# Projecting queries, keys and values of the first batch inside the last step of the phase before, with a shorter order of first loads

### Which function is being tuned?

```python
p = silu(ctx @ pre_w1) @ pre_w2                       # ctx (16, 64, 96)
h = concatenate([p, x], axis=1)                       # (16, 320, 128)
for l in range(4):
    xi, z = split(rmsnorm(h, norm_w[l]) @ in_proj_w[l].T)   # 256 channels each
    xi = silu(conv(xi, conv_w[l], taps=4) + conv_b[l])
    dt, B, C = split(xi @ x_proj_w[l].T)              # 8, 16 and 16 columns
    dt = softplus(dt @ dt_proj_w[l].T + dt_proj_b[l])
    s[t] = exp(dt * A) * s[t-1] + dt * B * xi         # 256 channels x 16 states
    y = (sum_over_states(s * C) + xi * D) * silu(z)
    h = h + y @ out_proj_w[l].T
x = rmsnorm(h, final_norm_w)[:, 64:]
n = ln(x, g1, b1)
x = attention(n @ Wq1, n @ Wk1, n @ Wv1) @ Wo1 + bo1 + x    # 16 heads of 64
x = attention(ln(x, g2, b2) @ Wq2, ctx @ Wk2, ctx @ Wv2) @ Wo2 + bo2 + x
x = geglu(ln(x, g3, b3)) + x
```

### Which lines change?

Four things change together.

- In the last step of the first phase the norms of batch 0 are computed earlier, the shift into XN is moved from VectorE to ScalarE (`fin_out`), and TensorE projects queries, keys and values of batch 0 between the reductions (`project`), through the two banks that the front of a step uses otherwise. ScalarE evicts all twelve units (`heads_out`). They are written over the input projection and convolution weights, whose buffer now belongs to both phases (`big`).
- The second phase begins with the scores of batch 0. The norm statistics of batch 1 stand in heads 0 and 1, and its projections in heads 3 to 13, with two banks in turn where there was one.
- The first loads: only batch 0 of x and only the convolution half of the first layer's `ip` stand ahead of the first convolution weights; the other halves and `A` follow later, and the exponential of `A` comes after the front of step 0.
- VectorE, and not ScalarE, copies the prepended tokens into H, and two matmuls that only kept TensorE busy (`keep_busy`) are left out of the last step.

```diff
+def heads_of_first(big):
+    n = INNER * S // P
+    return (big[:, 0:n].rearrange("p (a s) -> p a s", s=S), big[:, n:2 * n].rearrange("p (a s) -> p a s", s=S),
+            big[:, 2 * n:3 * n].rearrange("p (t e) -> p t e", e=INNER))
+def mamba_phase(nc, H, X, XN, vec, eye, ones, ctxT, wq, wk, wv, big, dram):
...
-        ip = sb("ip", [P, L, 2 * DI])
-        cw = sb("cw", [P, L, DC, DI])
+        ip = big[:, 0:L * 2 * DI].rearrange("p (l e) -> p l e", e=2 * DI)
+        cw = big[:, L * 2 * DI:].rearrange("p (l k e) -> p l k e", k=DC, e=DI)
+        q0, k0, v0 = heads_of_first(big)
...
         def _(sp):
             for dst, src in ((w1, dram["pre_w1"]), (ctxT[:], dram["ctxT"]), (w2, dram["pre_w2"])):
                 sp.dma_start(dst, src).then_inc(pre_in, 16)
-            sp.dma_start(H[:, :, SC:T], dram["xT"]).then_inc(x_in, 16)
-            for dst, src in ((ones[:], dram["ones"]), (ch[:], dram["ch"]), (A[:], dram["al"])):
+            sp.dma_start(H[:, 0, SC:T], dram["xT"][:, 0]).then_inc(x_in[0], 16)
+            for dst, src in ((ones[:], dram["ones"]), (ch[:], dram["ch"])):
                 sp.dma_start(dst, src).then_inc(small_in, 16)
+            sp.dma_start(ip[:, 0, 0:DI], dram["ip"][0][:, 0:DI]).then_inc(front_in[0], 16)
+            sp.dma_start(cw[:, 0], dram["cw"](0)).then_inc(front_in[0], 16)
+            sp.dma_start(ip[:, 0, DI:], dram["ip"][0][:, DI:]).then_inc(z_in, 16)
...
-            front_weights(0)
             proj_weights(0)
+            sp.dma_start(A[:], dram["al"]).then_inc(a_in, 16)
+            sp.dma_start(H[:, 1, SC:T], dram["xT"][:, 1]).then_inc(x_in[1], 16)
             sp.dma_start(eye[:], dram["eye"]).then_inc(eye_in, 16)
...
         def _(act):
             act.wait_ge(pre_mm, 1)
             nc.scalar.activation(pre, psP[0][:, 0:B * SC], ACT.Silu).then_inc(pre_act, 1)
-            act.wait_ge(pre_mm, 2)
-            nc.scalar.activation(H[:, :, 0:SC], psP[1][:, 0:B * SC].rearrange("p (b t) -> p b t", t=SC),
-                                 ACT.Copy).then_inc(pre_act, 1)
             nc.scalar.preload_act_table_set("natural_log_exp_and_others")
-            act.wait_ge(consts_set, 1)
-            act.wait_ge(small_in, 16 * 3)
-            nc.scalar.activation(A[:], A[:], ACT.Exp).then_inc(a_exp, 1)
-            act.wait_ge(a_exp, 1)
-            nc.scalar.activation(A[:], A[:], ACT.Copy, scale=-1.0).then_inc(a_ready, 1)
+            def decay_rates():
+                act.wait_ge(a_in, 16)
+                nc.scalar.activation(A[:], A[:], ACT.Exp).then_inc(a_exp, 1)
+                act.wait_ge(a_exp, 1)
+                nc.scalar.activation(A[:], A[:], ACT.Copy, scale=-1.0).then_inc(a_ready, 1)
...
                 if j == 0:
-                    act.wait_ge(h_updated, STEPS - 1)
+                    act.wait_ge(out_done, STEPS - 1)
                 else:
                     act.wait_ge(fin_xc, 1)
-                nc.scalar.activation(fsq, fxc if j else H[:, fb, SC:T], ACT.Square).then_inc(fin_sq, 1)
+                nc.scalar.activation(fsq, fxc if j else psP[1][:, SC:T], ACT.Square).then_inc(fin_sq, 1)
+            def fin_out():
+                act.wait_ge(fin_scaled, 1)
+                nc.scalar.activation(XN[:, fb], fxc, ACT.Identity, bias=vec[:, V_B:V_B + 1]).then_inc(fin_xn, 1)
+            def heads_out(n):
+                act.wait_ge(heads_done, n + 1)
+                src = psP[n % 2][:]
+                if n < 4:
+                    nc.scalar.activation(q0[:, 2 * n:2 * n + 2, :].rearrange("p a s -> p (a s)"), src, ACT.Copy,
+                                         scale=QSCALE).then_inc(heads_evac, 1)
+                elif n < 8:
+                    nc.scalar.activation(k0[:, 2 * n - 8:2 * n - 6, :].rearrange("p a s -> p (a s)"), src,
+                                         ACT.Copy).then_inc(heads_evac, 1)
+                else:
+                    nc.scalar.activation(v0[:, (n - 8) // 2, n % 2 * BANK:(n % 2 + 1) * BANK], src,
+                                         ACT.Copy).then_inc(heads_evac, 1)
             def fin_deviation(j):
...
             square(0)
             rstd(0)
             front_out(0)
+            decay_rates()
+            act.wait_ge(a_ready, 1)
             decay(0, 0)
             drive_input(0, 0)
             decay(0, 1)
-            for U in range(STEPS):
+            for U in range(STEPS - 1):
                 f = U + 1
                 for i in (3, 5, 6, 2, 7, 8, 9):
                     decay(U, i)
-                if f < STEPS:
-                    square(f)
-                    if U > 0:
-                        residual(U - 1)
-                    rstd(f)
+                square(f)
+                if U > 0:
+                    residual(U - 1)
+                rstd(f)
                 decay(U, 4)
                 drive_input(U, 1)
-                if f < STEPS:
-                    front_out(f)
-                else:
-                    residual(U - 1)
-                    fin_square(0)
-                    fin_deviation(0)
-                    fin_square(1)
-                    fin_deviation(1)
+                front_out(f)
                 decay(U, 10)
                 decay(U, 11)
-                if f < STEPS:
-                    drive_input(f, 0)
-                    decay(f, 0)
-                    decay(f, 1)
+                drive_input(f, 0)
+                decay(f, 0)
+                decay(f, 1)
+            for i in (3, 5, 6, 2, 7):
+                decay(STEPS - 1, i)
+            fin_square(0)
+            residual(STEPS - 2)
+            decay(STEPS - 1, 8)
+            fin_deviation(0)
+            decay(STEPS - 1, 4)
+            drive_input(STEPS - 1, 1)
+            decay(STEPS - 1, 9)
+            fin_square(1)
+            fin_deviation(1)
+            decay(STEPS - 1, 11)
+            fin_out()
+            for n in range(4):
+                heads_out(n)
+            decay(STEPS - 1, 10)
+            for n in range(4, NQKV):
+                heads_out(n)
             residual(STEPS - 1)
         @block.vector
...
                 dve.wait_ge(fin_rs, 2)
                 nc.vector.scalar_tensor_tensor(fxc, fxc, vec[:, V_G:V_G + 1], frs, ALU.mult,
                                                ALU.mult).then_inc(fin_scaled, 1)
-                dve.wait_ge(fin_scaled, 1)
-                nc.vector.tensor_scalar(XN[:, fb], fxc, vec[:, V_B:V_B + 1], None, ALU.add)
-            dve.wait_ge(small_in, 16 * 3)
+            dve.wait_ge(pre_mm, 2)
+            nc.vector.tensor_copy(H[:, :, 0:SC], psP[1][:, 0:B * SC].rearrange("p (b t) -> p b t", t=SC)
+                                  ).then_inc(pre_act, 1)
+            dve.wait_ge(small_in, 16 * 2)
             dve.wait_ge(front_in[0], 16 * 2)
...
                     normalise(f)
+                else:
+                    fin_norm()
                 drive(U, 5)
                 scan(U, 4)
                 if f == STEPS:
-                    fin_norm()
+                    fin_centre()
                 scan(U, 5)
                 drive(U, 6)
+                drive(U, 7)
                 if f == STEPS:
-                    fin_centre()
-                drive(U, 7)
+                    fin_scale()
                 scan(U, 6)
                 scan(U, 7)
                 if f == STEPS:
                     gate(U, 0)
-                    fin_scale()
                 drive(U, 8)
                 drive(U, 9)
...
+                if f == 0:
+                    pe.wait_ge(z_in, 16)
                 nc.tensor.matmul(bank[:, t0:T], ip[:, f // B, DI + h * P:DI + (h + 1) * P], xn[:, DC - 1 + t0:],
                                  start=True, stop=True).then_inc(proj_done, 1)
...
-                        pe.wait_ge(fin_ln, 2)
+                        pe.wait_ge(heads_evac, NQKV)
                     nc.tensor.matmul(psP[1][:, t0:T], eye[:], seq(U)[:, t0:], start=True, stop=False)
                 pe.wait_ge(g_ready, U * NH + h + 1)
...
+            def project(n):
+                if n < 2:
+                    pe.wait_ge(fin_xn, 1)
+                else:
+                    pe.wait_ge(heads_evac, n - 1)
+                if n < 8:
+                    w = (wq, wk)[n // 4]
+                    for i in range(2):
+                        c = (n % 4 * 2 + i) * P
+                        last = nc.tensor.matmul(psP[n % 2][:, i * S:(i + 1) * S], w[:, c:c + P], XN[:, fb],
+                                                start=True, stop=True)
+                else:
+                    t, half = (n - 8) // 2, n % 2
+                    last = nc.tensor.matmul(psP[n % 2][:], XN[:, fb, t * P:(t + 1) * P],
+                                            wv[:, half * BANK:(half + 1) * BANK], start=True, stop=True)
+                last.then_inc(heads_done, 1)
...
                     out_proj(U - 1, 0)
-                    keep_busy(2)
+                    if f < STEPS:
+                        keep_busy(2)
                     out_proj(U - 1, 1)
                 if f < STEPS:
```

(144 more changed lines are left out.)

29 lines of the change are left out of this document (9 added, 20 removed).

### What does the profiler show before the change?

The page is one execution under the profiler, slowest core; times in us unless marked ns, Lnnn a source line. Parts: engine busy times, 40 slices in busy tenths (PEclk is TensorE's granted clock), DMA queues, the critical chain, the costliest instruction groups (busy, mean ns, idle before and its releaser), DMA issues. The chain is left out here.

```text
span 466.0 us, 5305 instructions; the slowest of 8 cores (458.7 to 466.0 us)
## 1 busy us (share of the span) xinstructions
PE 403.3 (87%) x1656; PEld 263.9 (57%) x1656; DVE 351.4 (75%) x380; ACT 268.9 (58%) x624; POOL 297.3 (64%) x192
## 2 busy tenths in 40 slices
PE   7704999999999999999999866598999899998786
PEld 3303565565566566556666744474655666666475
DVE  0139999999999999999999989635566445667724
ACT  4478398586695784894894851143534423635324
POOL 0258999899999999999997985501334223332110
PEclk9955999999999999999999899799999879999989
DMA  6499195394685870951953910060000000000000
GB/s 139 137 193 273 17 280 174 88 287 164 178 241 217 201 255 7 246 202 19 215 177 79 291 40 0 0 197 30 0 0 2 1 0 1 1 1 0 2 0 23
DMA packets 22195, 51.05 MB, mean 110 GB/s; under 512 B 3060, under 2 KB 10968, under 8 KB 22168
## 3 DMA queue, kind: packets, MB, share of 16 engines
q1 hardware_dynamic: 22168, 50.72, 39.1%
HBM read 50.13 MB, written 0.59 MB: 109 GB/s over the span
## 5 line engine op out<-in xcount | busy, mean ns | idle before, releaser
L246 POOL TENSOR_TENSOR hs<-hs,Cb 128x960 f32<-128x960 f32 (+1 forms) x96 | 180.5, 1906 | 20.6 <-DVE hs L487 18.9
L641 PE MATMUL psY<-hs,eye 128*128 128x320 f32 (+1 forms) x512 | 144.0, 432 | 7.5 <-POOL hs L246 7.5
L487 DVE TENSOR_TENSOR_SCAN hs<-dA,psB 128x960 f32<-128x960 f32 (+1 forms) x72 | 130.4, 1838 | 0.1
L641 PEld LDWEIGHTS psY<-hs,eye 128*128 128x128 f32 x512 | 99.7, 197 | 46.4 <-POOL hs L246 9.7
L386 ACT ACTIVATE dA<-dt,A 128x319 f32<-128x319 f32 x184 | 85.7, 547 | 0.0
L467 DVE TENSOR_TENSOR psB<-Bb,psV 128x960 f32<-128x960 f32 (+1 forms) x72 | 70.1, 1002 | 18.2 <-DMA Bb<-bc_rows 17.8
L836 POOL TENSOR_TENSOR pr<-pr,rinv 128x512 f32<-128x512 f32 x32 | 33.5, 1047 | 73.9 <-DVE rinv L1311 73.9
L234 POOL TENSOR_TENSOR dB<-Bb,dtu 128x960 f32<-128x960 f32 x24 | 53.4, 2227 | 5.2 <-DMA Bb<-bc_rows 5.2
L487 DVE TENSOR_TENSOR_SCAN hs<-psB,dB 128x960 f32<-128x960 f32 x24 | 51.6, 2151 | 4.7 <-ACT psB L386 4.1
L1172 ACT ACTIVATE pr<-at_S,nmax 128x256 f32<-128x256 f32 x64 | 29.7, 473 | 27.2 <-DVE nmax L1305 27.2
L907 PE MATMUL at_S<-k,q 64*128 64x256 f32 x128 | 36.8, 418 | 3.2 <-ACT pr L1172 2.3
(11 more groups left out here) (167 smaller groups left out, 522.7 us busy)
## 6 DMA issues: line engine op xcount, KB each, us to landing
Bb<-bc_rows SPq DMA_DIRECT2D x40, 480.0 KB, 6.7
Cb<-bc_rows SPq DMA_DIRECT2D x30, 480.0 KB, 10.4
Cb<-bc_rows SPq DMA_DIRECT2D x10, 384.0 KB, 9.5
cw<-in_cw SPq DMA_DIRECT2D x4, 512.0 KB, 8.7
Bb<-bc_rows SPq DMA_DIRECT2D x8, 160.0 KB, 8.2
ip<-in_ip SPq DMA_DIRECT2D x4, 256.0 KB, 7.6
wq<-in_wq SPq DMA_DIRECT2D x2, 512.0 KB, 10.2
wo<-in_wo SPq DMA_DIRECT2D x2, 512.0 KB, 11.0
```

The source lines that it names most:

```text
L246: nc.gpsimd.tensor_tensor(hs[:, r, 0:n, t0:], hs[:, r, 0:n, t0:], Cb[:, U % 2, n0:n0 + n, t0:], ALU.mult).then_inc(z_done, 1)
L487: nc.vector.tensor_tensor_scan(hs[:, (U * NP + i) % HRING, 0:n].rearrange("p n t -> p (n t)"), decays, drive, 0.0, ALU.mult, ALU.add).then ...
L641: last = nc.tensor.matmul(psY[:, t0:T], eye[:], hs[:, (U * NP + i) % HRING, m, t0:], start=False, stop=(n0 + m == NS - 1))
```

### How long did it take before?

| | before |
|---|---|
| median of 3 runs | 465.44 us (464.92 to 465.49) |
| time of the profiled execution | 467.78 us |
| its span, slowest core (all cores 458.7 to 466.0) | 466.0 us |
| TensorE busy | 403.3 us (87%) |
| VectorE busy | 351.4 us (75%) |
| GpSimd busy | 297.3 us (64%) |
| ScalarE busy | 268.9 us (58%) |

### What was predicted before the run?

Three bounds: the second phase's opening stretch of projections and norms, VectorE's pace ending the first phase, and the fold's wait for weights at the start. Gains 9.3 + 1.5 + 1.2 = 12.0 us gave 453.5 us, range 450 to 458 us.

### Did it help?

New time over old: 0.986, so faster.

| | before | changed |
|---|---|---|
| time, median of 4 runs | 465.26 us (464.92 to 465.49) | 458.87 us (457.83 to 461.05) |
| ratio | 1 | 0.986 (95% interval 0.9818 to 0.9903) |
| profiled execution: time, span of the slowest core | 467.78, 466.0 us | 459.26, 457.5 us |
| spans of all cores in that execution | 458.7 to 466.0 us | 452.8 to 457.5 us |
| VectorE busy | 351.4 us | 342.3 us |

What follows compares the result with a forecast made beforehand.

Steps and rivals of the forecast that it cites:

- what the first heads lose: Second phase's start: a 13.6 us stretch goes, less 1.8 for statistics matmuls and 2.5 for lost projections; 9.3 us gained.
- The last step of the first phase: End of first phase: 2.2 us gained for VectorE, 1.0 for the clock, less 1.7 of spilled projections; 1.5 us gained.
- The start: First loads: the fold waits less for convolution weights; about 1.2 us gained, provided the row broadcasts move with it.
- The strongest way to a slower kernel: Projections and evictions delay decays and reductions, last step grows 10.6 us, first heads lose 5 us more than allowed: 467 us.

### Why was the prediction wrong?

The forecast was 453.5 us, the sum of 9.3 us gained in the second phase, 1.5 in the last step of the first and 1.2 at the start. The kernel took 458.87 us against 465.26. The side was right, and the sums of two terms of three came out near; the third was mis-sized by 7 us.

**The step that failed: what the first heads lose.** The projections of batch 0 and the norm of batch 1 took the first 13.6 us of the second phase. The prediction took this stretch away, charged 1.8 us for the norm's three matmuls, and 2.5 us for the missing filler while the first softmax runs, and put nothing down for waits in the queues or for TensorE's clock. That left 9.3 us. Over all cores the second phase reached the same point (the context's keys) only 2.3 us sooner, 58.3 us after its start instead of 60.6. So the moved work and the lost filler cost 11.3 us, and not 4.3.

**The main cause: TensorE's lower clock in the first heads, and the norm of batch 1 in their queues.** Without projections to fill its gaps, TensorE went to the lower level of its clock on all eight cores, 2.5 to 5.2 us after the start of the phase. On the slowest core it was busy for 13.34 of the first 18 us at a mean granted clock of 0.57, and scores took 2.07 us instead of 1.13. To this came the norm. The mean, the square and the deviation are a chain across three engines, and ScalarE's two links of it stood in its queue directly ahead of the exponentials of the next head. ScalarE waited 3.77 us and 4.06 us for them, with the next exponentials ready behind, and the scores two heads on wait for these. The projections of batch 1 began 17.4 us into the phase. The Trainium skill ("TensorE: Matmul & The Clock Gate", in Part 1 under the architectural detail) calls the queues of ScalarE and VectorE strictly first in, first out; the trace agrees, with those two waits.

The queue waits did not start the fall of the clock. When it fell, TensorE had waited at most 0.93 us at a time in the phase, and for the exponentials of the first head, which stand ahead of the norm's square.

Two kernels size the causes. They ran on another chip than the changed kernel; the kernel before had a median core of 461.5 us on the one and 462.05 us on the other. With the order kept and five filler matmuls put into TensorE's gaps, the clock stayed at 1.00 on all eight cores, the waits were still 2.37 and 2.24 us, and the context's keys came after 53.7 us instead of 58.3. So the clock was worth 4.6 us (4.4 us on the six cores where it fell later) and is the larger part. With the norm one head later and no filler, ScalarE's waits were 0 and 0.30 us, and on the five of eight cores where the clock stayed at 1.00 the keys came after 50.0 us: the waits at full clock were worth another 3.7 us. Over all eight cores, with three where the clock fell, the keys came after 51.3 us, the median core's span fell from 455.5 to 445.25 us, and one run took 452.05 us, where the kernel before took 466.24. So the gain was there to be had, and moving the norm gave back 7.0 us of it. That 60.6 less 51.3 is just the 9.3 us forecast is luck, since the 51.3 us are a mean over two levels of the clock.

Why moving the norm also kept the clock up on most cores is not shown. It took away both the waits in ScalarE's queue and some of TensorE's idle time, by putting the mean's matmul into a gap of 0.92 us. It did not keep it surely: three of eight cores fell 2.5 to 2.6 us into the phase, ahead of everything that had been moved, as two cores of the changed kernel had. That none fell so early with filler, whose first matmul stands 2.8 us into the phase, is chance as far as these runs show. No kernel had the norm moved and the filler as well.

**The last step of the first phase: right in its sum, each part larger than stated.** The forecast was 1.5 us: 2.2 for a shift that VectorE loses, 1.0 for the clock that recovers, less 1.7 of projections that spill over the end. The step went from a mean of 36.3 us to 34.7, 1.6 us. Before, VectorE's last scan ended 31.1 us after the start of the step on six cores (mean granted clock 0.74 in the first 13 us) and 29.4 us after it on two (0.87 and 1.00); in the changed kernel it ended after 26.1 to 26.3 us on all eight. So VectorE gained 3.3 us on the cores with the higher clock, and the other six gained 1.7 us more, which goes with their clock and is 1.3 us in the mean of all. From the last scan to the end of the step it took 5.2 to 5.9 us before and 8.57 us now: the spill was 3.0 us. TensorE's queue sets this end: it was busy for 21.42 of the last 22.1 us, and without the last three projections the step was 2.5 to 2.7 us shorter on three of four cores, as three units of 0.86 us should be. That the parts cancelled is luck. They did not on every core: the slowest core was one of the two with the higher clock, and gained 0.15 us.

**The start: near in the mean, mostly by two cores.** Forecast 1.2 us, measured 1.7 (mean of eight cores, up to the last step). Of that mean some 1 us comes from two cores of the kernel before, one on which VectorE waited for the row broadcasts of its first drive until 31.19 us and one whose clock fell in the first front; without them the gain is 0.7 us. The fold, VectorE's multiplication of the first convolution weights by the input projection's, starts as soon as both have landed. It started at 9.61 to 10.49 us instead of 10.05 to 11.83. The change also puts the exponential and the sign of the decay rates (two operations of 0.31 us) behind the first front, where they hold up ScalarE's first drive input. Where VectorE's first drive waits for that input, it stands 14.30 us idle since the normalisation instead of 13.62 us, and 0.68 us of the gain is lost. With the old loads put back the median core was 2.7 us slower. The fold started 0.9 us later, and on five of eight cores the clock fell in the first front, which made them 2.8 us later at the end of step 7 than the changed kernel, and the other three 0.7 us.

**The strongest way to a slower kernel did not happen.** It had the projections and their evictions grow the last step by 10.6 us. The step got shorter: TensorE's idle time took them up, and ScalarE was busy for 9.03 of the last 22.1 us. Its other half, first heads that lose 5 us more than allowed, did happen with 7 us, and gave back most of what taking away the projection stretch was to save.

**What stays open.** From the context's keys to the end the changed kernel took 97.2 to 98.8 us, the one with filler 95.6 to 95.7 (six cores) and the one with the norm moved 95.6 to 100.5, all with the same work. The time goes with the mean granted clock of that stretch: 95.6 us at 0.98, 98.6 to 99.2 us at 0.95 and 100.5 us at 0.93, in the kernel before as well. Why the clock falls there on some cores and not on others was not settled, and neither was why it falls 2.5 to 2.6 us into the second phase on some.

### What carries over to other kernels?

A small chain across engines (mean, square, variance, root) must not be charged by its busy time when it goes into a loop: ask for each link which instruction stands behind it in the same in-order queue, and put it where its input is already there. Moving this norm one loop turn down brought the context's keys 7.0 us forward, where taking away the whole projection stretch had brought them 2.3 us. When filler is moved out of a stretch, price the stretch once with its matmuls at the lower clock as well. A forecast from the slowest core of one execution should be held against the other cores: here that core had the latest row broadcasts and a higher clock in the last step than six of the others, and neither was typical.

### What did the runs show of the hardware?

TensorE's granted clock fell with hardly any idle time ahead of it. On the changed kernel's slowest core TensorE was busy for 21.42 of 22.1 us and then for 2.55 of 2.59 us at 1.00, and from 302.20 us, where the fall stands, to 315 us the clock was 0.50; the scores at 301.31 us, which lie across the fall, took 1.23 us instead of 1.13. Its longest single wait in the 18 us was 1.92 us. In the first 18 us of the phase the clock was 1.00 with 17.52 us busy on eight of eight cores, 1.00 with 16.85 us busy in another kernel, and in that kernel on another core 0.62. The same program on the same chip thus takes either level in a stretch, and a gap of 4.5 us at the context's keys (50.0 against 54.5 us) follows from it.

VectorE's scale by weight and deviation took 1.93 us in the kernel before, while GpSimd multiplied (285.68 us, beside GpSimd from 285.52 to 287.32), and 0.47 us in the changed kernel, where GpSimd was idle. The shift took 2.19 us on VectorE beside a GpSimd multiplication and 0.51 us on ScalarE; the same shift for batch 1 took 0.35 us on VectorE at 314.59 us, where GpSimd was idle. The Trainium skill ("SBUF — State Buffer", section "Who interferes with whom") tells of a port pair that VectorE and GpSimd take in turns for a whole instruction; these durations agree with it.
